# Two-layer graph network: SyncE fetches one tile of every other turn row by row

## The diff under test

In every second turn one tile of group 1 (layer 0) or group 5 (layer 1) is no longer gathered by GpSimd. SyncE loads the 128 node numbers of that tile into registers, 12 at a time, issues one DMA of 256 bytes for each row into `rows_b`, and then moves the whole tile into `gat` with one DMA. The rows are spread over the 14 steps of two turns as `ROW_PARTS` says. VectorE waits for `rows_there` before it adds up that group. The loops of SyncE and GpSimd run over pairs of turns. All node numbers are loaded once, ahead of the first index load; `ZERO_COLS`, with which ScalarE clears the sums, goes from 395 to 316. The semaphores `picked` and `picked_up` exist only for the groups that use them.

```diff
+ROWS_OF = ((1, TILES - 1), (5, TILES - 2))
+ROWS = P
+ROW_TURNS = TURNS // 2
+ROW_PARTS = ((12, 12, 12, 12, 12, 12, 12), (12, 12, 12, 8, 0, 0, 0))
+ROWS_ON, ROWS_THERE = 4, 5
@@ sync
+            for (g, j), nodes in zip(ROWS_OF, row_src):
+                sp.dma_start(nodes.rearrange("o (t e) -> o t e", t=ROW_TURNS),
+                             src_row.rearrange("o (t two u j p) -> o t two u j p", two=2, u=RING, j=TILES, p=P)[:, :, 1, g, j, :]
+                             ).then_inc(row_src_in, 16)
+            def fetch_rows(table, layer, pair, turn, step):
+                first, count = sum(sum(ROW_PARTS, ())[:turn * RING + step]), ROW_PARTS[turn][step]
+                if not count:
+                    return
+                nodes = [sp.alloc_register(f"row{next(row_no)}") for _ in range(count)]
+                sp.load(nodes, row_src[layer][:, bass.ds(pair * ROWS + first, count)])
+                for e, node in enumerate(nodes):
+                    row = sp.snap(node, donate=True, min_val=0, max_val=N - 1)
+                    sp.dma_start(rows_b[first + e:first + e + 1, :], table[bass.ds(row, 1), :]).then_inc(row_fetched, 16)
+            def rows_to_group(layer, m, turn, step):
+                g, j = ROWS_OF[layer]
+                if turn and step == ROWS_ON:
+                    all_rows = sp.snap(m * (16 * ROWS // 2))
+                    sp.wait_ge(msg_made[g], m)
+                    carry_wait(sp)
+                    sp.wait_ge(row_fetched, all_rows)
+                    carry_wait(sp)
+                    sp.dma_start(gat[:, g, j * D:(j + 1) * D], rows_b[:]).then_inc(rows_on, 16)
+                if turn and step == ROWS_THERE:
+                    all_on = sp.snap(m * 8)
+                    sp.wait_ge(rows_on, all_on)
+                    carry_wait(sp)
+                    sp.sem_inc(rows_there, 1)
@@ layer 0, each step, behind the loads of idx and attr
+            sp.wait_ge(row_src_in, 32)
+                            fetch_rows(x, 0, pair, turn, u)
+                            rows_to_group(0, m, turn, u)
@@ layer 1, each step, behind the loads of idx, B_win, dst_row and ew
+                            fetch_rows(A_dram, 1, pair, turn, u)
+                            rows_to_group(1, m, turn, u)
@@ gpsimd
+                        if turn and u == ROWS_OF[layer][0]:
+                            gather_group(table, m, u, tiles - 1)
@@ vector, turn0 and turn1
+                rows_sent = dve.snap(m // 2 + 1)
+                    if u == ROWS_OF[layer][0]:
+                        dve.wait_ge(rows_there, rows_sent)
```

More of the change, by code:

```diff
@@ L1 @@
+import itertools
 from contextlib import ExitStack
@@ L33 @@
 LN_EPS = 1e-5
-ZERO_COLS = 395
+ZERO_COLS = 316
 STEPS = 5
@@ L47 @@
 PICKS = len(SLOTS)
-assert all(v < u and len(steps) * CHUNK == P for picks in PICKED for u, steps in picks.items() for v in steps)
+assert all(v < u and len(steps) * CHUNK in (ROWS, P) for picks in PICKED for u, steps in picks.items() for v in steps)
+assert all(sum(map(sum, ROW_PARTS)) == ROWS for _ in ROWS_OF) and TURNS % 2 == 0
 assert set(PICKED[1]) <= set(PICKED[0]) and WIN + PICKS <= P and PICKS <= BLK and COLS >= TURNS * P
@@ L129, in build @@
         turned = sb("turned", [D, PICKS, P])
+        row_src = [nodes1[p:p + 1, 0:ROW_TURNS * ROWS].bitcast(I32) for p in (WIN + PICKS, WIN + PICKS + 1)]
+        rows_b = sb("rows_b", [P, D])
         idx = sb("idx", [P, RING, TILES], I32)
@@ L201, in build @@
         sum_kept = ring_sem("sum_kept")
+        row_src_in = sem("row_src_in")
+        row_fetched = sem("row_fetched")
+        rows_on = sem("rows_on")
+        rows_there = sem("rows_there")
         attr_in = ring_sem("attr_in")
         attr_up = ring_sem("attr_up")
-        picked_up = ring_sem("picked_up")
+        picked_up = {u: sem(f"picked_up{u}") for u in SLOTS}
         ew_in = ring_sem("ew_in")
@@ L212, in build @@
         B_spread = ring_sem("B_spread")
-        picked = ring_sem("picked")
+        picked = {u: sem(f"picked{u}") for u in SLOTS}
         res_in = sem("res_in")
@@ L306, in build @@
         ALL_STORED = 16 * (1 + 3 * BATCHES)
+        row_no = itertools.count()
         start_regs = {nc.sync.engine: nc.sync.alloc_register("window_start")}
@@ L349, in _ @@
         def _(sp):
-            def load_groups0(k):
[L351 to L357, removed]
+            for (g, j), nodes in zip(ROWS_OF, row_src):
+                sp.dma_start(nodes.rearrange("o (t e) -> o t e", t=ROW_TURNS),
+                             src_row.rearrange("o (t two u j p) -> o t two u j p", two=2, u=RING, j=TILES, p=P)[:, :, 1, g, j, :]
+                             ).then_inc(row_src_in, 16)
@@ new lines, in load_groups0 @@
+            def load_groups0(k):
+                with sp.Fori(0, TURNS // 2) as pair:
+                    for turn in range(2):
+                        t = pair * 2 + turn
+                        m = turn_no(sp, k, t)
+                        for u in range(RING):
+                            sp.wait_ge(added[u], m)
+                            sp.dma_start(idx[:, u, :], src_v(t, u)).then_inc(idx_in[u], 16)
+                            sp.dma_start(attr[:, u, :], ea_v(t, u)).then_inc(attr_in[u], 16)
+                            fetch_rows(x, 0, pair, turn, u)
+                            rows_to_group(0, m, turn, u)
@@ L375, in _ @@
             with sp.Fori(0, n_pass) as k:
[L376 to L397, removed]
+                with sp.Fori(0, TURNS // 2) as pair:
+                    for turn in range(2):
+                        t = pair * 2 + turn
+                        own = turn_no(sp, k, t)
+                        m = turn_no(sp, k + n_pass, t)
+                        for u in range(RING):
+                            v = (u - IDX_BEHIND) % RING
+                            if u < IDX_BEHIND:
+                                load_idx(t, v, m)
+                            else:
+                                load_idx(t + 1, v, m + 1)
+                            start = window_start(sp, k, t, u)
+                            sp.wait_ge(stored, ALL_STORED)
+                            sp.wait_ge(B_spread[u], own)
+                            sp.dma_start(B_win[0:WIN, u, :], B_dram[bass.ds(start, WIN), :]).then_inc(B_in[u], 16)
+                            v, c = last_user(u, own)
+                            sp.wait_ge(B_spread[v], c)
+                            sp.dma_start(dst_cols(u).rearrange("p j q -> p (j q)"), dst_row_v(t, u)
+                                         ).then_inc(dst_spread[u], 16)
+                            sp.dma_start(hotT[WIN:WIN + 1, u % 2].rearrange("p j q -> p (j q)"), ew_v(t, u)
+                                         ).then_inc(ew_in[u], 16)
+                            fetch_rows(A_dram, 1, pair, turn, u)
+                            rows_to_group(1, m, turn, u)
@@ L421, in gather_pass, with gather_turn @@
                 table = A_dram if layer else x
[L422 to L427, removed]
+                def gather_turn(t, turn, groups):
+                    m = turn_no(pool, k, t)
+                    for u in range(groups):
+                        tiles = tiles_gathered(layer, u)
+                        if turn and u == ROWS_OF[layer][0]:
+                            gather_group(table, m, u, tiles - 1)
+                        else:
+                            gather_group(table, m, u, tiles)
+                    return m
+                with pool.Fori(0, TURNS // 2 - 1) as pair:
+                    for turn in range(2):
+                        gather_turn(pair * 2 + turn, turn, RING)
+                gather_turn(TURNS - 2, 0, RING)
+                m = gather_turn(TURNS - 1, 1, RING - 1)
                 gather_group(table, m, RING - 1, LAST_TILES)
@@ L693, in _ @@
             first_credit(dve, hot_made, added, sum_kept)
+            dve.sem_inc(rows_there, 1)
             def first_starts():
@@ L843, in turn0 @@
                     dve.wait_ge(attr_up[u], m)
+                    if u == ROWS_OF[0][0]:
+                        dve.wait_ge(rows_there, rows_sent)
                     add_up(0, u, m)
@@ L892, in turn1 @@
                     dve.wait_ge(B_spread[u], own + 1)
+                    if u == ROWS_OF[1][0]:
+                        dve.wait_ge(rows_there, rows_sent)
                     add_up(1, u, m)
```

## The computation

```python
# layer 0
msg = relu(x[src] + edge_attr);  agg = segment_sum(msg, dst)
x1  = layernorm(x + relu(((1 + eps) * x + agg) @ W.T + b))
# layer 1
m   = relu(concat([x1[src], x1[dst], e]) @ W1 + b1) @ W2 + b2
out = layernorm(x1 + segment_sum(m, dst))
```

## Where the time went without the edit

| what | before |
|---|---|
| time, median of 3 | 3741.92 us (3740.09 to 3742.0) |
| the profiled execution, its time and its span | 3740.85 us, 3739.0 us |
| GpSimd (POOL) busy | 2768.2 us, 74% of the span |
| TensorE (PE) busy | 2288.2 us, 61% |
| ScalarE (ACT) busy | 1916.1 us, 51% |
| VectorE (DVE) busy | 1840.3 us, 49% |
| chain that ended last | POOL 65%, issue 24%, DVE 4%, PE 3% |
| mean busy share of the 16 DMA engines, most slices | two tenths |

### Its profile

How to read it: one execution, slowest core, us unless ns; L and a number is a source line. 1 busy time by engine, 2 the same in 40 slices (tenths; PEclk the granted TensorE clock), 3 DMA queues, 4 the chain that set the end, 5 groups by cost and what they waited for, 6 DMA issues and landing times.

```text
span 3739.0 us, 72987 instructions
## 1 busy us (share of the span) xinstructions
PE 2288.2 (61%) x11195; PEld 1914.9 (51%) x11196; DVE 1840.3 (49%) x16430; ACT 1916.1 (51%) x11738; POOL 2768.2 (74%) x2940
## 2 busy tenths in 40 slices
PE   3565556566556555565565666665766766665666
PEld 2443444444444444344365656665666656665565
DVE  5454545454455545455444444444544444454454
ACT  4454545464555546455454545544644555464554
POOL 7777777777777777777477777777777777777775
PEclk8665666566666666666556656556655666666666
DMA  4222222222222222222122222322322222222322
GB/s 118 66 62 60 63 65 63 61 64 66 63 62 63 65 63 62 63 66 63 43 77 70 77 72 73 82 69 73 82 73 77 77 73 77 73 82 64 82 77 56
DMA packets 237463, 260.61 MB, mean 70 GB/s; under 512 B 134348, under 2 KB 145580, under 8 KB 236944
## 3 DMA queue, kind: packets, MB, share of 16 engines
q1 hardware_dynamic: 129400, 135.75, 12.4%
q0 software_dynamic: 93824, 96.26, 11.8%
q10 hardware_dynamic: 13784, 24.83, 2.1%
HBM read 243.66 MB, written 12.93 MB: 69 GB/s over the span
## 4 chain that ended last, share of the span: by engine, by line
POOL 65%; issue 24%; DVE 4%; PE 3%; DVEq 2%; ACT 1%; POOLq 1%; DMA 0%; ACTq 0%; SPq 0%
POOL gat L415 65%; DVE turned L302 2%; PE sum_ps L591 1%; DVEq L295 1%; PE z_ps L670 1%; DVEq L300 1%; PE z_ps L603 1%; POOLq L312 0%; PE wide_ps L644 0%; DVEq L334 0%; DVE x_b L823 0%; DVE gat L832 0%; PE z_ps L613 0%; DVE hot L773 0%; PE z_ps L623 0%
## 5 line engine op out<-in xcount | busy, mean ns | idle before, releaser
L415 POOL DMA_INDIRECT gat<-A_dram,idx x1480 | 1396.5, 944 | 491.8 <-issue 491.8
L415 POOL DMA_INDIRECT gat<-in_x,idx x1452 | 1370.8, 944 | 448.7 <-issue 442.3
L591 PE MATMUL sum_ps<-hot,msg 128*64 128x96 f32 (+1 forms) x6272 | 1014.3, 348 | 580.3 <-ACT msg L483 574.4
L302 DVE COPY turned<-nodes 64x1 f32 x14336 | 969.4, 149 | 716.4 <-issue 712.1
L591 PEld LDWEIGHTS sum_ps<-hot,msg 128*64 128x64 f32 (+1 forms) x6272 | 921.9, 214 | 677.5 <-ACT msg L483 667.4
L498 ACT ACTIVATE turned<-nodes 64x1 f32 x10752 | 1058.5, 186 | 342.1 <-issue 339.8
L670 PE MATMUL z_ps<-B_win,attr 97*128 97x64 f32 x3136 | 646.2, 394 | 435.5 <-ACT attr L540 435.4
L670 PEld LDWEIGHTS z_ps<-B_win,attr 97*128 97x128 f32 x3136 | 615.7, 302 | 472.9 <-ACT attr L540 259.3
L483 ACT ACTIVATE msg<-gat 128x512 f32<-128x512 f32 x392 | 246.2, 628 | 708.1 <-DVE gat L835 518.2
L773 DVE TENSOR_TENSOR hot<-dst_rel,wide_ps 128x768 f32<-128x768 f32 x392 | 367.5, 943 | 301.3 <-issue 301.3
L832 DVE TENSOR_TENSOR gat<-z_ps,gat 128x512 f32<-128x512 f32 x392 | 256.2, 653 | 488.9 <-PE z_ps L623 161.7
(11 more groups left out here) (83 smaller groups left out, 775.0 us busy)
## 6 DMA issues: line engine op xcount, KB each, us to landing
attr<-in_dst_row SPq DMA_DIRECT2D x196, 384.0 KB
attr<-in_ea SPq DMA_DIRECT2D x196, 256.0 KB
gat<-A_dram,idx POOLq DMA_INDIRECT x1480
gat<-in_x,idx POOLq DMA_INDIRECT x1452
idx<-in_src SPq DMA_DIRECT2D x395, 4.0 KB
B_win<-B_dram SPq DMA_DIRECT2D x196, 24.0 KB
x_b<-in_x ACTq DMA_DIRECT2D x15, 224.0 KB, 2.8
x_b<-x_dram ACTq DMA_DIRECT2D x15, 224.0 KB, 2.9
```

The source lines that it names most:

```text
L302: ins = copy(turned[:, SLOTS[u], e:e + 1], col)
L415: pool.indirect_dma_start(out=gat[:, u, j * D:(j + 1) * D], out_offset=None, in_=table[:, :], in_offset=bass.IndirectOffsetOnAxis(ap=idx[: ...
L591: mm = pe.matmul(sum_ps[u % 2][0:rows, 0:WIN], msg[:, u, j, 0:rows], hot[:, u, j, :], start=(j == 0), stop=(j == TILES - 1))
```

## Measured

The edit cost 1.6% of the run time.

The kernel with the change takes 3803.79 us (median; 3795.82 to 3810.99) against 3741.96 us: ratio 1.0164, 95% interval 1.0152 to 1.0176. It is 1.6% slower. The forecast was 3721 us, with 3706 to 3780 us as the range.

The account below looks back on a forecast made before the run. The prediction took GpSimd's descriptor work for the gathers as the bound. It summed 35 - 4 - 6 - 5 = 20 us saved from 3741.96 us, forecasting 3721 us, range 3706 to 3780 us.

Parts of the forecast that it names:

- SyncE's step of 9.1 us in layer 1: Layer 1, SyncE: twelve rows at about 6.2 us plus 2.9 us of its own work, just under GpSimd's 9.4 us.
- 5 us for the consumers: Layer 1: SyncE may hold up the consumers a little, as destination loads wait for TensorE; 5 us lost.
- the one two groups back: Layer 1: SyncE's load of destinations waits for TensorE two groups back; part of the reason for 5 us lost.
- up to 6 us for the node lists: Kernel start: SyncE waits for node lists before the first index load, costing up to 6 us.
- A gather is worth 1.25 us of GpSimd's time: Both layers, GpSimd: 0.944 us busy plus 0.30 us issue per gather; 28 gathers fewer save 35 us.
- The last turns of each layer: Ends of both layers: the chain of waits runs through VectorE and TensorE, so about 4 us is not won.
- The other side: Layer 1, SyncE: row issue 0.6 us makes steps 11.3 us, two turns 139 us, total 3830 us; chance of slower 0.28.

## Looking back

### Why the prediction was wrong

**The main cause: in layer 1 the row fetches took SyncE's time, 6.2 us for each block of twelve, and held up the loads that the other engines wait for.** Without the fetches in layer 1, all else of the change left in, the kernel took 3729.4 us instead of 3803.8 us: they cost 74 us. With register loads of 7.0 us in place of each block, and no row transfer in layer 1 at all, it took 3861.1 us. So it is SyncE's time, not the transfers: a load of indices for which GpSimd waited in layer 1 was in use 2.4 us behind its issue (median) with the fetches and with the register loads alike. TensorE's clock does not explain it: its mean granted clock, as a share of full speed, was 0.622 before, 0.611 with the change, and 0.601 in an execution of 3732.7 us without fetches in layer 1.

**The step that failed** is the one of the prediction that set SyncE's step of 9.1 us in layer 1 "just under" the 9.4 us that GpSimd takes for a group, and from that allowed 5 us for the consumers; it cost 74 us. The sizes were right: twelve fetches took 4.8 us (0.40 us a row, 0.42 forecast), with their register load 6.2 us as forecast, and the steps 8.9 to 9.6 us. The comparison was wrong. 9.4 us is GpSimd's mean. The loads of destinations wait for TensorE, which must be done with one of two buffers, and these do not come free at the mean pace. A turn has seven groups, so its first group takes the buffer of the group just before it, not of the one two groups back, as the prediction had it for all. And in every second turn TensorE stops for the projection and the norm of a batch of nodes. Before the change, in a stretch of layer 1, the loads of destinations (SPq), and the two TensorE lines (PE) that belong to their long gaps:
```profile
2591.99 0.32 SPq L394 DMA_DIRECT2D attr<-in_dst_row  x1
2601.18 3.22 PE L603 MATMUL z_ps<-W,hT 65*128 65x64 f32 x14 [4.43 <-DVE hT L904]
2619.34 0.32 SPq L394 DMA_DIRECT2D attr<-in_dst_row  x1
2622.61 0.32 SPq L394 DMA_DIRECT2D attr<-in_dst_row  x1
2631.21 0.32 SPq L394 DMA_DIRECT2D attr<-in_dst_row  x1
2637.55 0.33 SPq L394 DMA_DIRECT2D attr<-in_dst_row  x1
2644.41 0.32 SPq L394 DMA_DIRECT2D attr<-in_dst_row  x1
2657.90 3.67 PE L670 MATMUL z_ps<-B_win,attr 97*128 97x64 f32 x16
2661.75 0.32 SPq L394 DMA_DIRECT2D attr<-in_dst_row  x1
2664.77 0.32 SPq L394 DMA_DIRECT2D attr<-in_dst_row  x1
```
The batch (its projection is L603) makes a gap of 27.4 us. Then the loads come 3.3 us and 6.3 to 8.6 us apart. At the end of the turn the next load waits until TensorE has spread the group just before it (L670, to 2661.57 us), 17.3 us; the one behind it follows after 3.0 us. After the change, with row fetches (L382) between them:
```profile
2678.95 0.32 SPq L449 DMA_DIRECT2D attr<-in_dst_row  x1
...
2688.03 0.32 SPq L449 DMA_DIRECT2D attr<-in_dst_row  x1
...
2697.60 0.32 SPq L449 DMA_DIRECT2D attr<-in_dst_row  x1
2698.01 0.27 SPq L451 DMA_DIRECT2D attr<-in_ew  x1
2699.50 4.81 SPq L382 DMA_DIRECT2D rows_b<-A_dram  x12
2704.51 0.36 SPq L423 DMA_DIRECT2D idx<-in_src  x1
2706.12 0.32 SPq L445 DMA_DIRECT2D B_win<-B_dram  x1
2706.54 0.37 SPq L449 DMA_DIRECT2D attr<-in_dst_row  x1
...
2715.97 0.37 SPq L449 DMA_DIRECT2D attr<-in_dst_row  x1
```
Now they are 8.9 to 9.6 us apart, those too that came 3 us behind the one before, and the engines behind can go no faster. The rows of a tile are spread over a pair of turns, and the timelines give, as means of ten pairs in the middle of the layer: the seven loads of a first turn, with seven blocks of fetches, took 59.6 us before, or 8.5 us for a group, and 73.4 us after; those of a second turn, with four blocks, 73.3 and 63.1 us. A pair grew from 132.9 to 136.5 us. Yet SyncE still stands: over two turns it waits 22.4 us for TensorE, 9.6 us of it ahead of the first load of a pair, behind the three steps without fetches, and 10.1 us ahead of the third load of a turn, mostly where the batch is. The fetches stand behind these waits in SyncE's program. So the work displaced did not fit: of SyncE's waits of 88.6 us in two turns 66 us were used. Half the fetches (64 rows in two turns) fit wholly: 3728.2 us, no more than with none. Whether all of them fit if they are spread otherwise over the steps was not tried.

**How it reached the end.** In layer 1 ScalarE waited 266.3 us for destinations, 88 times, where before it had waited 4.4 us, once. SyncE also issued index loads late, so that GpSimd, the engine that was relieved, waited 54.2 us for them in layer 1; and the last groups came 22 us later behind the last gather. In us, 54.2 + 22.0, less what 14 gathers save (17.5) and the issue gaps that fell into those waits (17 x 0.30 = 5.1), is 53.6 us; layer 1 grew by 53.8 us.

**The start was mis-sized.** I allowed up to 6 us for the node lists that SyncE loads first. The first gather was 4.6 us late, which fits. What I did not count is that the fetches of the first turn stand between the index loads: the second group's load went out at 15.36 us instead of 2.78 us, and GpSimd waited 10.1 us for it. The load was also slow: GpSimd was ready for it 7.3 us behind its issue, and it took 16.6 us; the two were not tried apart. Together the two delays are 14.7 us, nearly all that 14 gathers saved in layer 0. With the first turn's loads put ahead of all fetches, and no fetches in layer 1, the kernel took 3717.9 us; with the loads left between the fetches of layer 0, and none in layer 1, it took 3729.4 us.

**What held.** A gather is worth 1.25 us of GpSimd's time, 17.5 us in a layer: in the run with neither of the two delays (no fetches in layer 1, the first turn's loads first) layer 1 took 17.3 us less from its first to its last gather than before the change. The last turns of each layer, where the prediction put 4 us as not won, kept back more than twice that: in that run the stretches behind the last gathers grew by 5.2 + 4.0 = 9.2 us. So 35 - 2.75 (one wait for indices left) - 9.2 = 23 us, and its span is 22.9 us shorter than that of the kernel before.

**The other side**, which the prediction put at about 3830 us with SyncE as the bound of layer 1, had the right engine and a wrong condition: it asked for 0.6 us for a row, where 0.40 us was enough. Its sum does not come out either: 128 rows at 0.6 us, eleven register loads at 1.2 us and fourteen steps at 2.9 us are 131 us in two turns, no more than GpSimd's 131 us, and not 139 us.

The Trainium skill's page "DMA: Bandwidth & Descriptors", section "Issuing engines are not separate DMA queues", says that issuing from several engines saves only the sequencer's time to initiate, "which is usually small relative to the DMA itself". For one small load this case agrees: a load of indices took 0.36 us of SyncE, and GpSimd could use it 2.4 us behind its issue. But twelve row fetches one behind the other added up to 4.8 us in which SyncE issued nothing else.

### What to carry to other kernels

When work goes to an engine that looks idle, don't compare its step with the mean pace of the bottleneck: look at what its waits follow. A queue that feeds a short ring has idle time in bursts, part of which it can't use, because the buffer that it waits for isn't free; here 22 of 89 us in two turns. A step that is shorter than the mean can still be too long where the work came in quick pairs: loads that had come 3 us apart came 9 us apart. And in the first turn, let the loads that start the pipeline go out before any new work of the same queue.

### What was not expected of the hardware

A small load was very late while the DMA engines were full. The chain of waits at the start of the kernel after (start us, length, what):
```profile
15.36 16.64 DMA idx<-in_src
```
These 4 KB took 16.64 us from issue to use, while the 16 DMA engines were busy with the inputs of the start; the windows of this stretch show the DMA share in the last column but one.
```profile
15.90:24.00 8.10, 0.00 (x0) 0.00 (x0) 5.97 (x15) 0.00 (x0) 5.26 (x6) 1.00 0.98 202
```
In the kernel before, the first index load, issued at 1.62 us, took 5.59 us, and no later one was waited for. That the large load of the transposed nodes (3,136 KB) is what stood in its way was not tried by itself.
